# Flamingo cross-attention on eight cores: identity transposes in two parts, key weights split first, first value weights in two loads, x loaded later, and a new order of calls in every stage

## What was changed

The identity transposes become 30, a wait for the first landing of the context, and then 10 more. ACT splits the first key weights ahead of the first context block, not behind it. The first value weights come in two loads of 256 KB, each with its own semaphore. x is loaded behind the second half of context chunk 1 and not between its halves, and PE takes the second chunk's keys and one value tile ahead of the transposes of x. ACT, DVE, POOL and PE also get another order of their calls in all later stages; the number and the sizes of these calls stay as they were.

```diff
@@ loads
             for i in range(CTX_LOADS):
                 load_ctx(c, i)
-                if (c, i) == (1, 0):
-                    sp.dma_start(xin[:, :], x).then_inc(x_ld, 16)
             if c == 0:
-                sp.dma_start(wv_raw[:, :, :], Wv[0]).then_inc(wv_ld, 16)
+                for i in range(2):
+                    half = slice(2 * i, 2 * i + 2)
+                    sp.dma_start(wv_raw[:, half, :], Wv[0][:, half, :]).then_inc(wv0_ld[i], 16)
                 sp.dma_start(biases[:, :], biases_d).then_inc(bias_ld, 16)
             elif c == 1:
+                sp.dma_start(xin[:, :], x).then_inc(x_ld, 16)
                 sp.dma_start(wq_raw[:, :, :], Wq[0]).then_inc(wq_ld, 16)
@@ ScalarE, first_wv_hi(i)
-            act.wait_ge(wv_ld, 16)
+            act.wait_ge(wv0_ld[i], 16)
             half = slice(2 * i, 2 * i + 2)
@@ ScalarE, start
-        ctx_hi(*CTX_UNITS[0])
         first_wk_hi()
-        for i in range(1, 4):
+        for i in range(0, 4):
             ctx_hi(*CTX_UNITS[i])
         for i in range(0, 2):
-            first_wv_hi(i)
+            first_wv_hi(i)
         k_hi(0, 0)
-        ctx_hi(*CTX_UNITS[4])
+        for i in range(4, 6):
+            ctx_hi(*CTX_UNITS[i])
         v_hi(0, 0)
@@ VectorE, start
         for i in range(0, 2):
             first_wv_lo(i)
+        k_lo(0, 0)
+        for i in range(4, 6):
+            ctx_lo(*CTX_UNITS[i])
         x_stats()
         x_mean_var()
         x_var_eps()
-        ctx_lo(*CTX_UNITS[4])
+        v_lo(0, 0)
         x_normalised()
-        ctx_lo(*CTX_UNITS[5])
...
@@ TensorE, start
         pe.wait_ge(id_rdy, 2)
-        keep_warm(36)
+        keep_warm(30)
+        pe.wait_ge(ctx_ld[0][0], 16)
+        keep_warm(10)
 
         keys(0, 0)
         for kt in range(0, 3):
             value_tile(0, kt)
+        keys(0, 1)
+        value_tile(0, 3)
         x_transposes()
-        keys(0, 1)
-        for kt in range(3, 6):
+        for kt in range(4, 6):
             value_tile(0, kt)
         query(0)
@@ TensorE, an odd stage (the other stages and engines in the same manner)
-                values(g, 0)
-                scores(g + 1, 0)
-                for kt in range(1, 5):
+                for kt in range(0, 2):
+                    scores(g + 1, kt)
+                values(g, 0)
+                scores(g + 1, 2)
+                for kt in range(1, 3):
                     values(g, kt)
...
```

More of the change, by code:

```diff
@@ L186, in build @@
     last_wo_ld = sem("last_wo_loaded")
+    wv0_ld = [sem(f"first_wv_half{i}_loaded") for i in range(2)]
     bias_ld = sem("biases_loaded")
@@ L399, in split_wv @@
             if pair < KVH // 2:
-                split(wv_raw, wv, wv_ld, wv_hi_s, wv_split, pair - 1, pair)
+                split(wv_raw, wv, wv_ld, wv_hi_s, wv_split, pair - 1, pair - 1)
         def split_wq(g, i):
@@ L422, in _ @@
             if g % 2 == 0:
+                for i in range(0, 2):
+                    split_wo(g, i)
+                for kt in range(0, 13):
+                    p_lo(g, kt)
+                split_wk(g + 2)
+                split_wv(g // 2 + 1)
+                for i in range(0, 2):
+                    split_wq(g + 2, i)
+            else:
                 split_wo(g, 0)
-                for kt in range(0, 4):
+                for kt in range(0, 7):
                     p_lo(g, kt)
-                split_wo(g, 1)
-                for kt in range(4, 13):
+                split_wk(g + 2)
+                for kt in range(7, 10):
                     p_lo(g, kt)
                 split_wq(g + 2, 0)
[L430 to L434, removed]
-                    p_lo(g, kt)
[L436 to L441, removed]
+                for kt in range(10, 13):
+                    p_lo(g, kt)
                 split_wo(g, 1)
@@ L445, in _ @@
         g = KVH - 2
+        split_wo(g, 0)
         p_lo(g, 0)
-        for i in range(0, 2):
-            split_wo(g, i)
+        split_wo(g, 1)
         for kt in range(1, 13):
@@ L582, in _ @@
         k_hi(0, 0)
-        ctx_hi(*CTX_UNITS[4])
+        for i in range(4, 6):
+            ctx_hi(*CTX_UNITS[i])
         v_hi(0, 0)
-        ctx_hi(*CTX_UNITS[5])
+        for i in range(0, 3):
+            first_wq_hi(i)
         x_hi()
-        for i in range(0, 4):
-            first_wq_hi(i)
+        ctx_hi(*CTX_UNITS[6])
         v_hi(0, 1)
+        first_wq_hi(3)
         k_hi(0, 1)
+        for i in range(7, 9):
+            ctx_hi(*CTX_UNITS[i])
         load_function_table()
-        for i in range(6, 8):
-            ctx_hi(*CTX_UNITS[i])
         q_copy(0)
         tanh_gates()
+        q_hi(0)
+        ctx_hi(*CTX_UNITS[9])
+        for kt in range(0, 2):
+            evict(0, kt)
         v_hi(0, 2)
-        q_hi(0)
-        for i in range(8, 10):
-            ctx_hi(*CTX_UNITS[i])
         k_hi(0, 2)
-        for kt in range(0, 3):
+        for kt in range(2, 4):
+            evict(0, kt)
+        k_hi(0, 3)
+        for kt in range(4, 12):
             evict(0, kt)
         v_hi(0, 3)
[L604 to L607, removed]
+        evict(0, 12)
         for g in range(KVH - 2):
@@ L611, in _ @@
                 q_copy(g + 1)
[L612 to L616, removed]
+                for c in range(0, 2):
+                    k_hi(g + 1, c)
                 q_hi(g + 1)
                 k_hi(g + 1, 2)
-                p_hi(g, 1)
-                for b in range(2, 4):
+                for b in range(0, 3):
                     exp(g, b)
-                p_hi(g, 2)
                 k_hi(g + 1, 3)
-                for kt in range(3, 5):
+                for kt in range(0, 3):
                     p_hi(g, kt)
+                exp(g, 3)
+                for kt in range(3, 6):
+                    p_hi(g, kt)
+                evict(g + 1, 0)
                 v_hi((g + 1) // 2, 4)
-                evict(g + 1, 0)
-                for b in range(4, 6):
+                exp(g, 4)
+                evict(g + 1, 1)
+                for b in range(5, 7):
                     exp(g, b)
-                for kt in range(5, 8):
+                for kt in range(6, 9):
                     p_hi(g, kt)
[L632 to L637, removed]
                 exp(g, 7)
-                p_hi(g, 10)
                 for kt in range(2, 4):
                     evict(g + 1, kt)
[L642 to L645, removed]
+                p_hi(g, 9)
+                v_hi((g + 1) // 2, 5)
+                p_hi(g, 10)
+                evict(g + 1, 4)
+                p_hi(g, 11)
+                v_hi((g + 1) // 2, 6)
+                evict(g + 1, 5)
+                p_hi(g, 12)
+                evict(g + 1, 6)
                 inverse_rows(g)
@@ L651, in _ @@
             else:
+                k_hi(g + 1, 0)
                 exp(g, 0)
-                k_hi(g + 1, 0)
+                q_copy(g + 1)
                 p_hi(g, 0)
[L655 to L659, removed]
+                for b in range(1, 3):
+                    exp(g, b)
                 k_hi(g + 1, 1)
+                for kt in range(1, 3):
+                    p_hi(g, kt)
+                k_hi(g + 1, 2)
@@ L661, in _ @@
                 q_hi(g + 1)
-                exp(g, 3)
-                k_hi(g + 1, 2)
                 p_hi(g, 3)
-                for b in range(4, 6):
+                for b in range(3, 6):
                     exp(g, b)
-                for kt in range(4, 9):
+                for kt in range(0, 3):
+                    evict(g + 1, kt)
+                for kt in range(4, 7):
                     p_hi(g, kt)
-                for kt in range(0, 2):
-                    evict(g + 1, kt)
-                p_hi(g, 9)
@@ L687, in _ @@
[L687 to L691, removed]
+                evict(g + 1, 3)
+                k_hi(g + 1, 3)
+                exp(g, 6)
+                p_hi(g, 7)
+                evict(g + 1, 4)
+                for kt in range(8, 11):
+                    p_hi(g, kt)
+                v_hi((g + 1) // 2, 0)
+                evict(g + 1, 5)
+                exp(g, 7)
+                evict(g + 1, 6)
@@ L693, in _ @@
+                for kt in range(11, 13):
+                    p_hi(g, kt)
+                for kt in range(7, 11):
+                    evict(g + 1, kt)
+                inverse_rows(g)
+                v_hi((g + 1) // 2, 1)
+                o_hi(g)
+                for kt in range(11, 13):
+                    evict(g + 1, kt)
+                for u in range(2, 4):
+                    v_hi((g + 1) // 2, u)
         g = KVH - 2
@@ L695, in _ @@
         exp(g, 0)
+        k_hi(g + 1, 0)
+        exp(g, 1)
         p_hi(g, 0)
[L697 to L703, removed]
+        k_hi(g + 1, 1)
+        p_hi(g, 1)
+        exp(g, 2)
+        q_hi(g + 1)
+        k_hi(g + 1, 2)
+        exp(g, 3)
+        for kt in range(2, 4):
             p_hi(g, kt)
-        q_hi(g + 1)
-        for kt in range(3, 5):
-            p_hi(g, kt)
+        exp(g, 4)
+        p_hi(g, 4)
         k_hi(g + 1, 3)
-        for b in range(4, 6):
```

(275 more changed lines are left out.)

13 lines of the change are left out of this document (removed).

## The program it belongs to

```python
def _L0_xattn_ref(query, kv, Wq, bq, Wkv, bkv, Wo, bo):      # 32 heads, 8 key/value heads, head size 128
    q = (query @ Wq + bq).reshape(B, L, NKV, G, HDIM)
    k_, v_ = jnp.split(kv @ Wkv + bkv, 2, axis=-1)           # kv: 1601 context rows of 512
    scores = jnp.einsum('blkgd,bmkd->bkglm', q, k) * scale
    attn = jax.nn.softmax(scores, axis=-1)
    o = jnp.einsum('bkglm,bmkd->blkgd', attn, v).reshape(B, L, NHEAD * HDIM)
    return o @ Wo + bo

x = x + jnp.tanh(g_xattn[0]) * _L0_xattn_ref(_layernorm(x, axis=-1), ctx_4096, Wq, bq, Wkv, bkv, Wo, bo)
x = x + jnp.tanh(g_ffn[0]) * _L0_ffn_ref(_layernorm(x, axis=-1), ...)   # routed low-rank feed-forward layer
```

## Where the time went without the edit

| what | value |
| --- | --- |
| median of 3 executions | 390.92 us (389.74 to 391.17) |
| profiled execution: its own time, and span of its slowest core (core 1) | 392.17 us, 390.6 us |
| spans of the eight cores | 386.0 to 390.6 us |
| PE, DVE, POOL, ACT busy on core 1 | 376.3, 287.1, 264.8, 230.3 us |
| PE busy on core 1 in 50 to 94 us, 94 to 138 us, 314 to 358 us | 43.58, 44.00, 42.46 of 44 us |
| first key weights on core 1: issue, time to landing | 1.06 us, 2.9 us |
| first value weights on core 1: issue, time to landing | 2.43 us, 8.3 us |

### Profiler output for the unedited kernel

The page is one execution under the profiler, slowest core; times in us unless marked ns, Lnnn a source line. Parts: engine busy times, 40 slices in busy tenths (PEclk is TensorE's granted clock), DMA queues, the critical chain, the costliest instruction groups (busy, mean ns, idle before and its releaser), DMA issues.

```text
span 390.6 us, 7328 instructions; the slowest of 8 cores (386.0 to 390.6 us)
## 1 busy us (share of the span) xinstructions
PE 376.3 (96%) x2091; PEld 323.2 (83%) x2091; DVE 287.1 (74%) x433; ACT 230.3 (59%) x389; POOL 264.8 (68%) x203
## 2 busy tenths in 40 slices
PE   6899899999999999999999999999999999999986
PEld 6899599878988999877988989987988989868672
DVE  0685869886888449876888449876898369989952
ACT  2366538863974427863975428863884438859510
POOL 0103816996599827997589727998589719998901
PEclk9699999999999999999999999999999999999999
DMA  7953031012300050013310051012410030070000
GB/s 177 318 194 111 27 107 29 14 44 107 129 7 3 0 215 29 4 52 108 110 28 2 0 210 34 3 54 74 143 29 0 3 107 2 15 284 3 1 2 27
DMA packets 6919, 27.38 MB, mean 70 GB/s; under 512 B 1120, under 2 KB 1632, under 8 KB 4704
## 3 DMA queue, kind: packets, MB, share of 16 engines
q1 hardware_dynamic: 6880, 26.92, 20.6%
HBM read 26.65 MB, written 0.26 MB: 69 GB/s over the span
## 4 chain that ended last, share of the span: by engine, by line
PE 89%; DVE 4%; issue 3%; ACT 2%; DMA 2%; DVEq 0%; ACTq 0%; SPq 0%
PE psum L1177 28%; PE psum L1179 27%; PE psum L1178 27%; PE psum L1226 5%; DVE running_max L813 2%; DMA ctx_raw<-in_ctxT 2%; ACT scoresT L509 1%; PE psum L1505 1%; PE psum L1500 0%; ACT ctx_hi L470 0%; DVE acc L874 0%; PE psum L1513 0%; DVE f_out L1169 0%; DVE row_sum L847 0%; DVE v_lo L801 0%
## 5 line engine op out<-in xcount | busy, mean ns | idle before, releaser
L391 POOL TENSOR_TENSOR pT_lo<-scoresT,pT_hi 128x512 fp32r<-128x512 f32 (+1 forms) x104 | 132.8, 1299 | 54.4 <-ACT pT_hi L548 54.1
L509 ACT ACTIVATE scoresT<-psum 128x512 f32<-128x512 f32 (+1 forms) x104 | 60.2, 594 | 29.8 <-PE psum L1179 24.8
L813 DVE TENSOR_TENSOR running_max<-psum,running_max 128x512 f32<-128x512 f32 (+1 forms) x88 | 60.6, 689 | 15.8 <-ACT scoresT L509 11.0
L532 ACT ACTIVATE scoresT<-scoresT 128x1024 f32<-128x1024 f32 (+1 forms) x64 | 56.2, 893 | 25.4 <-DVE scoresT L825 24.7
L548 ACT ACTIVATE pT_hi<-scoresT 128x512 fp32r<-128x512 f32 (+1 forms) x104 | 63.5, 627 | 7.9 <-PE psum L1179 5.3
L825 DVE TENSOR_TENSOR scoresT<-scoresT,psum 128x1024 f32<-128x1024 f32 (+1 forms) x64 | 62.4, 1013 | 6.7 <-PE psum L1226 6.7
L841 DVE TENSOR_TENSOR psum<-psum,scoresT 128x512 f32<-128x512 f32 x88 | 61.2, 695 | 5.1
L1177 PE MATMUL psum<-wv_hi,ctx_lo 128*128 128x256 f32 (+1 forms) x208 | 59.0, 284 | 0.0
L1179 PE MATMUL psum<-wv_hi,ctx_hi 128*128 128x256 f32 (+1 forms) x208 | 58.5, 281 | 0.0
L1178 PE MATMUL psum<-wv_lo,ctx_hi 128*128 128x256 f32 (+1 forms) x208 | 58.3, 280 | 0.0
L1177 PE MATMUL psum<-ctx_hi,wk_lo 128*128 128x384 f32 (+1 forms) x128 | 47.0, 367 | 3.8 <-DVE ctx_lo L773 3.8
(11 more groups left out here) (142 smaller groups left out, 703.5 us busy)
## 6 DMA issues: line engine op xcount, KB each, us to landing
wq_raw<-in_Wq SPq DMA_DIRECT2D x8, 1024.0 KB, 4.9
wo_raw<-in_Wo SPq DMA_DIRECT2D x7, 1024.0 KB, 4.9
ctx_raw<-in_ctxT SPq DMA_DIRECT2D x6, 384.0 KB, 9.4
wk_raw<-in_Wk SPq DMA_DIRECT2D x8, 256.0 KB, 2.7
wv_raw<-in_Wv SPq DMA_DIRECT2D x4, 512.0 KB, 3.7
last_wo_raw<-in_Wo SPq DMA_DIRECT2D x1, 1024.0 KB, 5.8
WbT<-in_WbT SPq DMA_DIRECT2D x1, 1024.0 KB, 8.3
ctx_raw<-in_ctxT SPq DMA_DIRECT2D x2, 449.0 KB, 14.2
```

Of the source, the lines that this page charges most:

```text
L391: pool.tensor_tensor(lo[0:n, :], sT[0:n, kt, :], f32(hi[0:n, :]), ALU.subtract)\
L509: act.activation(sT[0:n, kt, :], bank(kt % S_RING)[0:n, :], ACT.Copy).then_inc(s_ev, 1)
L532: act.activation(part, part, ACT.Exp).then_inc(ex_s, 1)
L813: dve.tensor_tensor(rmax[0:n, :], bank(kt % S_RING)[0:n, :], so_far, ALU.max).then_inc(mx_s, 1)
```

## Timing with the edit

The edit saved 0.6% of the run time.

| | before | after |
| --- | --- | --- |
| median of 9 executions | 389.79 us (389.24 to 391.17) | 387.41 us (387.00 to 388.86) |
| ratio after to before | | 0.994, 95% interval 0.9927 to 0.9954 |
| profiled execution: own time, span of the slowest core | 392.17, 390.6 us | 387.39, 385.9 us |

What follows compares the result with a forecast made beforehand. TensorE was taken to bound the body. Core 1 was to go 390.6 − 3.4 − 1.0 = 386.2 us; with other cores up to 388.1 setting the end, 3 us came off the median: 387.9 us, between 385.9 and 390.3.

Steps and rivals of the forecast that it cites:

- The body is bound by TensorE: Kernel body: TensorE is busy nearly without a break, so a new order of calls wins little, some 0.5 us either way.
- The slowest core is decided in its first 18 us: Start of core 1: it took 390.6 us, where cores 6 and 5 with nearly full clock took 386.4 and 386.0.
- a lost clock of 3.4 us: Core 1, after the first key product starts: granted clock of 0.88 then 0.55 costs 3.4 us, which the change saves.
- a late first product: Core 1's start: first key product at 11.54 us after 2.96 us idle; starting 2.1 us earlier counts about 1 us.
- 386.2 was forecast: End of core 1: 390.6 less 3.4 us of lost clock and 1.0 us of the start.
- table load and split leave the path: ScalarE's start: key weights land at about 4 us, so 1.28 us table load and split precede the context at 7.58.
- The ten transposes behind the landing fill the pause: TensorE's start: thirty transposes end near 7.5 us, ten more near 9.4, so the 2.96 us pause shrinks to almost nothing.
- Off the median come 3 us: Whole kernel: other cores, up to 388.1 us, then set the end and lose less, so the median becomes 387.9 us.
- On the other side: Six stages: TensorE waits 0.7 us each, while one core's clock still falls at the start: 392.5 us; slower had chance 0.08.

## Afterwards

### Why the prediction was right, and where a step of it missed

**Main cause of the gain: ScalarE splits the first key weights ahead of the first context block, which shortens TensorE's pause ahead of the first product, so that TensorE's clock falls there on far fewer cores, and seldom on the one that ends last.** The kernel took 387.41 us after the change and 389.79 before (ratio 0.994). With only the key weights moved first it took 388.38 us beside 390.01 for the kernel before (0.9958), and with the whole change except that order 389.46 beside 390.17 (0.998): by both ratios, about two thirds of the gain. A core is counted as one with a fallen clock when the mean clock granted to its TensorE was 0.996 or less. In 38 executions of the kernel before that was so on 95 of 304 cores, in every execution at least on one, and the slowest core was one of them in 36. With the key weights first alone it was 3 of 40, in the changed kernel 3 of 72, and with the change less this order 14 of 80. A core with a fallen clock ended at 388.1 us in the median, one without at 386.2, in the kernel before.

Point by point:

- *The body is bound by TensorE and its new order can win little.* Right. From the first stage's row maximum on VectorE to the last stage's core 1 took 296.8 us before and 297.3 after. The new start (the change up to the first stage on every engine) with the old stages and one swap at the end (row inverse ahead of the bias product) left cores with a full clock at 385.2 us, the whole change at 385.3.
- *The slowest core is decided in its first 18 us, by a lost clock of 3.4 us and a late first product.* Right in kind: on core 1 the first row maximum came 5.2 us earlier, and the core ended at 385.8 us where 386.2 was forecast. The two sizes were rough. Before the change TensorE stood idle from 10.50 to 11.50 us, at a granted clock of 0.53, so about 0.5 of the 3.4 us cost nothing; and part of the 5.2 us is luck, since the first context had landed by 6.13 us in the traced execution after and at 7.58 in the one before.
- *The key weights land near 4 us, so table load and split leave the path.* Right: on core 1 the load started at 4.30 us and took 1.28 us. With the context landing at nearly the same time, 7.25 us on core 5 after and 7.32 on core 4 before, the first product came at 8.81 and not 11.28 us. The Trainium skill (ScalarE: Activation LUTs, What ACT_TABLE_LOAD costs) gives about 1,283 ns for such a load, and the trace agrees with its 1.28 us.
- *The ten transposes behind the landing fill the pause.* This step missed. With nothing but the identity transposes split into 30 and, behind the landing, 10, the kernel took 389.79 us, ratio 0.9987 (0.9966 to 1.0008), and the clock still fell on 19 of 72 cores. On core 3 the ten end near 8.65 us, and 2.62 us of pause stay behind them, as table load and key weights still come after the landing. The changed kernel with the transposes back in one part, 36 of them, took 387.46 us and lost nothing.
- *Off the median come 3 us, since the other cores then set the end.* The mechanism was right; 2.4 us were measured. The base of that sum, 390.92 us, was the median of three executions, and nine gave 389.79. That 387.9 us lies so near to 387.41 is in part luck: a base 1.1 us too high against cores with a full clock that also ended 0.9 us earlier, which the sum left out.
- *What the sum left out.* Cores with a full clock also ended earlier, 385.3 us in place of 386.2. About 0.5 us of it comes with the rest of the new start (386.1 with the key weights moved alone, 385.6 with the whole start and the old stages): with the key weights alone TensorE still waited up to 1.51 us for the normalised x ahead of its transposes, and the changed kernel, where the second chunk's keys stand before them, shows no such wait. Whether that order, the later load of x or the value weights in two loads did it wasn't tried apart. The last 0.4 us fell between that run and the same with VectorE's bias product put behind the last row inverse (385.6 to 385.2 us), but that this swap is the cause isn't shown: ahead of the row inverse's matmuls TensorE waits about 0.5 us on all eight traced cores of either run, and the wait of 1.47 us that the swap could save was seen on 2 of the 32 cores traced without it.
- *On the other side, stages that wait 0.7 us each for probabilities or the running maximum, with a clock that still falls on one core, could make it 392.5 us.* The clock did fall, in 2 of 9 executions, but these took 388.79 and 388.86 us: the stages of core 1 took 0.5 us more in all and not 0.7 each.

How often the clock falls in the new start is known only roughly: in 9 of 25 executions over the three kernels that have it whole (the changed one, and the new start with the old stages, without and with the swap at the end). Those took 388.3 to 389.1 us, and most of the others 387.0 to 387.9, so a median of few executions moves by up to 1 us with their share.

### What to carry to other kernels

Look at each core's clock before its busy times: a kernel's time is that of its slowest core, and in the kernel before that was a core with a fallen clock in 36 of 38 executions. What depends only on an earlier transfer (the function table, other operands) belongs ahead of the landing of a later one, so that it doesn't stand between that landing and the first product. Filling the pause with idle work, without that, made no difference that could be told (389.79 beside 390.01 us). Judge such a change by counts over many executions and cores, since one trace may show a good or a bad draw of the landings.

### What the runs showed of the hardware that wasn't expected

- The length of a pause alone doesn't settle whether the clock falls. TensorE kept 1.00 from 6 to 18 us after pauses of 2.93 us (before, core 6) and 1.50 us (after, core 1), and fell to 0.50 after 2.62 us (the change with the context block ahead of the key weights, core 5) and to 0.57 after 1.56 us (the change with the transposes in one part, core 4). The Trainium skill (TensorE: Matmul & The Clock Gate, What's actually happening) says that activity is what releases a clock throttled by default to half rate; the stretch at 0.50 agrees with that rate.
- The same VectorE product (base bias times gate, 128 × 512, float32, one tensor operand) took 0.49 us with GpSimd at rest, and 0.95 or 2.20 us while GpSimd subtracted tiles of about 1.26 us (3.78 us for three). 2.20 − 0.95 = 1.25 us is the length of one such subtraction, which reads as a wait for a gap between two of them; no run tested it. The Trainium skill (GPSIMD Engine Reference, Specifications) says that GpSimd shares its SBUF interfaces with VectorE and contends with those of its instructions that run in a two-port performance mode or have two SBUF inputs. The longer times beside GpSimd agree with such contention; whether this product is of either kind no run shows.
- The first context load landed between 4.96 and 7.58 us on the eight cores of one execution of the kernel before, though all eight issue it near 1.50 us, and the late cores are others from one traced execution to the next.
